# Summing all six groups of a learned edge layer on TensorE, two units to a matmul

### What does this kernel compute?

```python
xs = jnp.concatenate([x[edge_src, :8], x[edge_dst, :8]], axis=1)
xv = jnp.concatenate([x[edge_src, 8:].reshape(E, 8, 3), x[edge_dst, 8:].reshape(E, 8, 3)], axis=1)
h = 2.0 ** 0.5 * jax.nn.relu(emb @ W1 / 10.0 ** 0.5)
w = (h @ W2 / 16.0 ** 0.5).reshape(E, 7, MUL, MOUT)
wa_s, wb_s, wa_g, wb_g, wc, wd, we = [w[:, i] for i in range(7)]
s_out = PW_S * (einsum('eu,euw->ew', xs, wa_s) + INV_SQRT3 * einsum('eui,ei,euw->ew', xv, y1, wb_s))
g_out = PW_S * (einsum('eu,euw->ew', xs, wa_g) + INV_SQRT3 * einsum('eui,ei,euw->ew', xv, y1, wb_g))
v_out = PW_V * (INV_SQRT3 * einsum('eu,ek,euw->ewk', xs, y1, wc) + INV_SQRT3 * einsum('eui,euw->ewi', xv, wd) + einsum('eui,ea,iak,euw->ewk', xv, y2, W3J121, we))
edge_ftr = concat([GAIN * tanh(s_out), (GAIN * tanh(g_out)[:, :, None] * v_out).reshape(E, 24)], axis=1) * norm[:, None]
return jax.ops.segment_sum(edge_ftr, edge_dst, num_segments=N)
```

### Which lines change?

All six groups go into `prod_k`, by one VectorE instruction of 768 columns a tile, and the reduce is gone. TensorE sums two units side by side: 8 matmuls of 384 columns a quad instead of 16 of 128, two behind each tile's products, so that `p_r` ends with the sum over even units and the sum over odd units. ScalarE copies `p_r` in two instructions, even units to `out6`, odd units to `odd`; one VectorE addition of 2688 columns a chunk joins them. To make room the mask becomes bf16 and some weights move to other buffers.

```diff
@@ -1706,13 +1706,15 @@
                 starts = sb("starts", [P, CH, D])
                 zf = sb("zf", [P, D, CH])
                 msgf, msg = zf, starts
-                mask = sb("mask_l2", [P, D, CH])
+                mask = sb("mask_l2", [P, D, CH], BF16)
                 same0 = sb("same0", [P, 2])
-                prod = [sb(f"prod{b}", [P, 2, 4, M, 16]) for b in range(2)]
-                prod_k = [sb(f"prod_k{b}", [P, NG - 2, 4, 16, M]) for b in range(2)]
+                prod_k = [sb(f"prod_k{b}", [P, NG, 4, 16, M]) for b in range(2)]
                 zt = [t[:, NG * M * CH:NG * M * CH + 4 * P].bitcast(F16).rearrange("p (a c) -> p a c", a=2) for t in (agg, spread)]
-                ws = [sb(f"ws{k}", [P, 3 * KM], BF16) for k in range(2)]
-                wv = [sb(f"wv{k}", [P, 3 * KM], BF16) for k in range(2)]
+                odd = sb("odd", [P, NG, M, CH])
+                room_s = sq[:].rearrange("p j f -> p (j f)")[:, NG * M * CH:NG * M * CH + 3 * KM].bitcast(BF16)
+                room_v = stat[:].rearrange("p j f -> p (j f)")[:, 0:3 * KM].bitcast(BF16)
+                ws = [room_s[:, k * 3 * KM:(k + 1) * 3 * KM] for k in range(2)]
+                wv = [room_v[:, k * 3 * KM:(k + 1) * 3 * KM] for k in range(2)]
                 wx = sb("wx", [P, KM], BF16)
                 is_low = sb("is_low", [P, 1])
                 ident_h = sb("ident_h", [P, P], F16)
@@ -1722,7 +1724,7 @@
                         for t in (agg, sq[:].rearrange("p j f -> p (j f)"))]
                 p_z = ps("p_z", [P, 2, 4 * P], F16)
                 p_t = [ps(f"p_t{b}", [P, 2, 512]) for b in range(3)]
-                p_r = ps("p_r", [P, 4 * 4 * M])
+                p_r = ps("p_r", [P, NG * 4, 2, M])
                 rows_in = [signal(f"rows_in{b}") for b in range(2)]
                 rest_in = [signal(f"rest_in{b}") for b in range(2)]
                 starts_in = signal("starts_in")
@@ -1743,7 +1745,7 @@
                 t_used = signal("t_used")
                 red_made = signal("red_made")
                 red_out = signal("red_out")
-                res_done = signal("res_done")
+                odd_added = signal("odd_added")
                 th_done = signal("th_done")
                 s_msg = signal("s_msg")
                 msg_done = signal("msg_done")
@@ -1772,8 +1774,6 @@
                 def by_k(t):
                     return t.rearrange("p (g k w) -> p g k w", k=16, w=M)
 
-                def by_w(t):
-                    return t.rearrange("p (g w k) -> p g k w", k=16, w=M)
                 with nc.Block() as block:
                     plan = []
                     for r in (0, 32, 64):
...
@@ -1815,7 +1815,7 @@
                         link(V.tensor_scalar(is_low[:], is_low[:], 1.0 / LOW - 1.0, 1.0, ALU.mult, ALU.add))
                         v.wait_ge(s_in, at(s_in, 16 * len(plan)))
                         link(V.tensor_scalar(f_s[:, 2 * KM:], f_s[:, 2 * KM:], KAP * PW_V, None, ALU.mult))
-                        link(V.tensor_scalar(by_w(q_s[:, 0:2 * KM]), by_k(f_s[:, 0:2 * KM]), KAP * PW_S, None, ALU.mult))
+                        link(V.tensor_scalar(by_k(q_s[:, 0:2 * KM]), by_k(f_s[:, 0:2 * KM]), KAP * PW_S, None, ALU.mult))
                         link(V.scalar_tensor_tensor(by_k(q_s[:, 2 * KM:])[:, 0], by_k(f_p[:])[:, 0], KAP * PW_V * math.sqrt(1.5),
                                                     by_k(f_s[:, 2 * KM:])[:, 0], ALU.mult, ALU.add))
                         link(V.tensor_scalar(f_v[:], f_v[:], KAP * PW_V / math.sqrt(3.0), None, ALU.mult))
...
@@ -1928,21 +1928,21 @@
                                 pe.wait_ge(t_used, c * CH - 1 if tile == 0 else c * CH)
                             into = p_t[tile % 3]
                             lhs_s, lhs_v = (zt[q % 2][:, h, t * P:(t + 1) * P] for h in range(2))
-                            nc.tensor.matmul(into[:, 0, KM:4 * KM], lhs_s, ws[0][:], start=True, stop=False)
-                            nc.tensor.matmul(into[:, 0, KM:4 * KM], lhs_s, ws[1][:], start=False, stop=True)
-                            nc.tensor.matmul(into[:, 1, 0:3 * KM], lhs_v, wv[0][:], start=True, stop=False)
+                            nc.tensor.matmul(into[:, 0, KM:4 * KM], lhs_s, ws[0], start=True, stop=False)
+                            nc.tensor.matmul(into[:, 0, KM:4 * KM], lhs_s, ws[1], start=False, stop=True)
+                            nc.tensor.matmul(into[:, 1, 0:3 * KM], lhs_v, wv[0], start=True, stop=False)
                             nc.tensor.matmul(into[:, 1, 2 * KM:3 * KM], lhs_s, wx[:], start=False, stop=False)
-                            nc.tensor.matmul(into[:, 1, 0:3 * KM], lhs_v, wv[1][:], start=False, stop=True).then_inc(t_made, 1)
+                            nc.tensor.matmul(into[:, 1, 0:3 * KM], lhs_v, wv[1], start=False, stop=True).then_inc(t_made, 1)
 
                         def sums(c, q, part):
 
                             if part == 0:
                                 pe.wait_ge(t_used, c * CH + 4 * q + 4)
                                 pe.wait_ge(red_out, c * Q + q + 1)
-                            for k in range(4 * part, 4 * part + 4):
-                                last = nc.tensor.matmul(p_r[:], ident[:],
-                                                        prod_k[q % 2][:, :, :, k].rearrange("p g t w -> p (g t) w"),
-                                                        start=(k == 0), stop=(k == 15))
+                            for k in range(4 * part, 4 * part + 4, 2):
+                                last = nc.tensor.matmul(p_r[:].rearrange("p a k w -> p (a k w)"), ident[:],
+                                                        prod_k[q % 2][:, :, :, k:k + 2, :].rearrange("p g t k w -> p (g t) (k w)"),
+                                                        start=(k == 0), stop=(k == 14))
                             if part == 3:
                                 last.then_inc(red_made, 1)
 
@@ -1984,13 +1984,17 @@
                                 act.wait_ge(t_made, (c * Q + q - 1) * 4)
                             A.activation(zt[q % 2], p_z[:], ACT.Copy).then_inc(zt_ready, 1)
 
-                        def summed(c, b, q):
+                        def summed(c, b, q, first=False):
                             act.wait_ge(red_made, c * Q + q + 3)
-                            A.activation(out6[b][:, 2:6, :, 4 * q:4 * q + 4].rearrange("p g w t -> p g t w"),
-                                         p_r[:].rearrange("p (g t w) -> p g t w", g=4, t=4), ACT.Copy).then_inc(red_out, 1)
+                            if q == 0 and not first:
+                                act.wait_ge(odd_added, c)
+                            for k, dest in ((0, out6[b]), (1, odd[:])):
+                                last = A.activation(dest[:, :, :, 4 * q:4 * q + 4].rearrange("p g w t -> p g t w"),
+                                                    p_r[:, :, k, :].rearrange("p (g t) w -> p g t w", g=NG), ACT.Copy)
+                            last.then_inc(red_out, 1)
 
                         def tanhs(c, b):
-                            act.wait_ge(res_done, c + 1)
+                            act.wait_ge(odd_added, c + 1)
                             A.activation(out6[b][:, 0:2], out6[b][:, 0:2], ACT.Tanh).then_inc(th_done, 1)
 
                         def mask_half(c, half, column):
@@ -2085,10 +2089,9 @@
                                     j = 2 * q + half
                                     if half == 1:
                                         if q >= 1:
-                                            summed(c, b, q - 1)
+                                            summed(c, b, q - 1, first)
                                         elif before:
                                             summed(c - 1, 1 - b, Q - 1)
-                                            tanhs(c - 1, 1 - b)
                                     if more:
                                         if j in (0, 1):
                                             fill_mask_half(c + 1, j, first or second)
@@ -2101,6 +2104,8 @@
                                         if 20 <= j < 23:
                                             low(c + 1, 1 - b, j - 20)
                                     if before:
+                                        if j == 4:
+                                            tanhs(c - 1, 1 - b)
                                         if j in (7, 8):
                                             msg_mask_half(c - 1, j - 7)
                                         if j in (17, 18):
@@ -2197,18 +2202,15 @@
                             tile = 4 * q + t
                             v.wait_ge(t_made, c * CH + tile + 1)
                             all_banks = p_t[tile % 3][:].rearrange("p h n -> p (h n)")
-                            h_w = hid[b][:, tile, :].rearrange("p (a k) -> p a k", a=1).to_broadcast([P, 2 * M, 16])
```

(39 more changed lines are left out.)

### What did one profiled run look like?

The page is one execution under the profiler, slowest core; times in us unless marked ns, Lnnn a source line. Parts: engine busy times, 40 slices in busy tenths (PEclk is TensorE's granted clock), DMA queues, the critical chain, the costliest instruction groups (busy, mean ns, idle before and its releaser), DMA issues. The chain is left out here.

```text
span 16531.5 us, 207304 instructions
## 1 busy us (share of the span) xinstructions
PE 6471.2 (39%) x87940; PEld 5599.6 (34%) x87940; DVE 5409.5 (33%) x7114; ACT 2018.4 (12%) x2367; POOL 7504.0 (45%) x7346
## 2 busy tenths in 40 slices
PE   1000000000027777878200000055665665665749
PEld 0000000000017777778200000044554554554648
DVE  4545540000060101010132232244554554554711
ACT  0111100000000000000111111122222222222300
POOL 5777777777731111110577777633233223223140
PEclk6555555555558898989555555577877887787879
DMA  4545430000007786878111111100000000000049
GB/s 147 169 169 180 166 107 0 0 0 0 0 25 277 285 296 227 302 274 313 44 40 35 35 37 32 24 16 18 19 23 19 18 24 19 18 24 19 30 163 334
DMA packets 516127, 1623.08 MB, mean 98 GB/s; under 512 B 233433, under 2 KB 315537, under 8 KB 424145
## 3 DMA queue, kind: packets, MB, share of 16 engines
q1 hardware_dynamic: 259312, 1346.26, 22.1%
q0 software_dynamic: 234368, 154.18, 5.0%
q10 hardware_dynamic: 21600, 110.00, 1.7%
HBM read 1262.48 MB, written 352.41 MB: 98 GB/s over the span
## 5 line engine op out<-in xcount | busy, mean ns | idle before, releaser
L197 POOL DMA_INDIRECT z_l<-table,idx_l x1568 | 1484.5, 947 | 3238.5 <-DMA dir_p<-unit 2743.8
L1943 PE MATMUL p_r<-prod_k,ident 128*128 128x128 f32 x12544 | 1856.4, 290 | 1326.3 <-issue 581.1
L1943 PEld LDWEIGHTS p_r<-prod_k,ident 128*128 128x128 f32 x12544 | 1682.2, 201 | 1438.9 <-issue 1178.2
L855 POOL DMA_INDIRECT adj<-worth,sq x1568 | 1659.8, 1059 | 548.8 <-issue 512.8
L197 POOL DMA_INDIRECT g_l<-table_l,idx_l x1568 | 1662.1, 1060 | 525.7 <-issue 515.7
L197 POOL DMA_INDIRECT g_gat<-table,idx_gat x1568 | 1622.8, 1035 | 562.2 <-issue 544.0
L2202 DVE TENSOR_TENSOR prod<-p_t,h_l 128x256 f32<-128x256 f32 x1568 | 660.9, 422 | 2271.5 <-remote 1450.4
L1023 PE MATMUL p_cnt<-hi,lo 128*128 128x98 bf16 x1568 | 263.1, 262 | 2187.4 <-issue 1987.9
L2203 DVE TENSOR_TENSOR prod_k<-p_t,h_l 128x512 f32<-128x512 f32 x1568 | 1072.3, 684 | 0.0
L1023 PEld LDWEIGHTS p_cnt<-hi,lo 128*128 128x128 bf16 x1568 | 143.5, 122 | 2307.0 <-issue 2095.6
L1011 PE MATMUL p_h<-wd,emb_s 80*128 80x128 f32 x392 | 104.1, 443 | 2037.1 <-DMA emb_s<-in_emb_t 981.7
(11 more groups left out here) (486 smaller groups left out, 13179.8 us busy)
## 6 DMA issues: line engine op xcount, KB each, us to landing
cells_cheb<-adj SPq DMA_DIRECT2D x560, 1344.0 KB
adj<-zeros SPq DMA_DIRECT2D x28, 7056.0 KB
cells_l<-adj SPq DMA_DIRECT2D x140, 1344.0 KB
cells_cheb<-adj SPq DMA_DIRECT2D x56, 672.0 KB
gat_rows<-prod_gat ACTq DMA_DIRECT2D x28, 952.0 KB
g_l<-table_l,idx_l POOLq DMA_INDIRECT x1568
start_rows<-zeros SPq DMA_DIRECT2D x28, 896.0 KB
scanned_rows<-msg_l ACTq DMA_DIRECT2D x28, 896.0 KB
```

Source lines behind the costliest of these rows:

```text
L197: return pool.indirect_dma_start(out=dest, out_offset=None, in_=table_ap, in_offset=bass.IndirectOffsetOnAxis(ap=index, axis=0))
L855: pool.indirect_dma_start(out=adj, out_offset=bass.IndirectOffsetOnAxis(ap=cell[:, t:t + 1], axis=0), in_=worth_u[:, t:t + 1], in_offset=N ...
L1943: last = nc.tensor.matmul(p_r[:], ident[:], prod_k[q % 2][:, :, :, k].rearrange("p g t w -> p (g t) w"), start=(k == 0), stop=(k == 15))
```

### How fast was the old version?

| | |
|---|---|
| time, median of 3 (lowest to highest) | 16456.14 us (16449.11 to 16459.86) |
| the profiled execution: time, span | 16533.37 us, 16531.5 us |
| granted TensorE clock, whole span | 0.677 |
| busy: PE, PEld, DVE, ACT, POOL | 6471.2, 5599.6, 5409.5, 2018.4, 7504.0 us |
| the sums on TensorE (L1943), 12544 instructions in the group shown | 1856.4 us busy, 290 ns mean |
| the products on VectorE (L2202, L2203) | 660.9 and 1072.3 us busy |

### What was predicted before the run?

TensorE was taken to set the pace between gathers, its standstill in gathers staying. Terms: 612 + 118 - 280 - 112 - 40 = about +300 us, lowered to +240, so 16,700 us, range 16,500 to 16,880.

### Faster or slower?

Slower: a run takes 2.0% more time than it did.

| | kernel before | changed kernel |
|---|---|---|
| median (lowest to highest) | 16452.62 us (16444.9 to 16459.86) | 16777.72 us (16770.25 to 16799.85) |
| ratio, 95% interval | | 1.0198 [1.0186, 1.021] |
| PE, PEld busy | 6471.2, 5599.6 us | 6977.2, 5148.0 us |
| DVE, ACT busy | 5409.5, 2018.4 us | 4995.8, 2199.0 us |
| granted clock, whole span | 0.677 | 0.695 |

The changed kernel is 325 us slower, 2.0%. TensorE is busier by 506 us, VectorE freer by 414 us. A second comparison with the kernel before, on another chip, gave 1.022 [1.0203, 1.0237].

What follows compares the result with a forecast made beforehand.

Steps and rivals of the forecast that it cites:

- The price of a column: TensorE's sums: 2 x 384 columns for 4 x 128 cost 0.39 us more a tile, 22 us a chunk, 612 us in all.
- ScalarE's second copy: Between one quad's sums and the next's: two copies of `p_r` cost TensorE 0.3 us a quad, 118 us in all.
- The refund from VectorE: Outside the gathers: TensorE's waits for VectorE end, about 10 us of a chunk, 280 us, some lost clock included.
- Fewer instructions: At the gathers: half as many sums instructions let TensorE run some 4 us further into each, saving 112 us.
- stand still behind TensorE: During gathers, about 66 us a chunk: TensorE starts hardly any instruction, VectorE stands still behind it; that time stays.
- The strongest other side: Around gathers instruction delivery sets TensorE's pace: standstill cut 15 us a chunk, 420 us, to about 16,340 us; faster had 0.14.
- The final discount: On the whole sum: about +300 us lowered to a forecast of +240, the copy's price being trusted least.
- smaller waits: 1 or 2 us a chunk of further waits go, saving 40 us.

### Why was the prediction right, and which of its terms were off?

It said that the changed kernel would be slower, 16,700 us with a range of 16,500 to 16,880; it takes 16,778 us, 325 us more than before.

The main cause is the columns that TensorE's sums stream. Between the gathers TensorE sets this layer's pace, and its sums for one tile of edges grew from 4 x 128 to 2 x 384 columns: 0.89 to 1.29 us from their start to the next product. With the two added groups left out of the sums and all else of the change kept, the kernel took 0.9896 of the time before, against 1.0198 for the full change: the columns cost 504 us (535 by the 1.022 of the second comparison), more than the whole loss of 325, and without them the rest of the change is a gain of 1%.

- **The price of a column was right; how many tiles pay it was not.** 0.39 us a tile was predicted and 0.40 measured. But the prediction charged it to all 1568 tiles (612 us). About 8 of a chunk's 56 tiles are worked off while GpSimd gathers (88 matmul records at 11 a tile, the mean of 20 gathers), where TensorE stands most of the time anyway; if only the other 48 pay, an estimate is 0.40 x 48 x 28 = 538 us. The 504 us were measured in the opposite direction, by taking the columns away; TensorE then waits for VectorE again, which takes back a part: its sums waited 159 us for the products in that run, and 42 us in the changed kernel.
- **ScalarE's second copy is on the path, and was priced low.** Predicted 0.3 us a quad, 118 us in all; with the second copy left out, the wait at the turn of the quad went from 0.53 to 0.17 us, and the time fell by 142 us. There is one PSUM buffer for the sums, so the next quad's sums wait for both copies, and only the products of one tile (0.7 us) stand between them.
- **The refund from VectorE was too large.** Predicted: TensorE's waits for VectorE end, 280 us. Leaving the reduce out of the kernel before, with TensorE's work unchanged, gave back 184 us. The 280 came from one window of 20 us in which TensorE had dropped from 172 matmul records to 135, taken as two or three windows a chunk; in the run without the reduce 68 of 140 us of the waits for VectorE were still there (11,500 to 15,000 us), 52 of them right behind the scans that VectorE makes between the products. In the changed kernel itself TensorE was slowed enough that these waits nearly end: 42 us in the whole run, 188 before. The 184 us leave out what VectorE's shorter product instruction adds.
- **Fewer instructions help, by about what was said, but only partly in the way that was said.** Predicted 112 us, from TensorE running some 4 us further into each gather. With the same columns in twice as many matmuls, and one copy in both kernels, the time differed by 137 us. Both keep the same pace between gathers (8.7 us a quad), so it lies at the gathers: TensorE does 0.7 tiles more during one (8.1 for 7.4, means of 20 gathers) and 1.3 more in the 20 us after it, 2.0 tiles or some 4.4 us of the 4.9 that 137 us are for each chunk. By which path fewer instructions help there was not isolated.
- **VectorE does not only stand behind TensorE in a gather.** The prediction had it stand still behind TensorE; that reading was wrong, but entered no term of the sum, as the time was said to stay. In a gather of the changed kernel VectorE multiplied one tile 58 us after TensorE had made its products and 42 us after VectorE's own previous instruction, and TensorE waited for that (the rows are in the last section).
- **The strongest other side did not come.** It had the standstill cut by 15 us a chunk. A gather of 70 us gave TensorE 7.3 tiles before and 8.0 after; at 2.2 us a tile that is under 2 us, and the 137 us of the fewer matmuls, the time behind the gather included, are 4.9 us a chunk.
- **The final discount was the wrong way.** The terms summed to +298; the prediction went down to +240 because it trusted the price of the copy least. That price was too low, not too high. That the terms themselves came within 27 us of the measured +325 is partly luck: the columns were put some 100 us too dear (612 for 504) and the refund some 100 us too large (280 for 184).

The four measured parts, VectorE -184, half as many matmuls -137, columns +504, second copy +142, sum to +325, the measured difference. As the 504 are the distance from the kernel with the two groups left out of the sums to the changed one, what the sum tests is the other three: they are -179 together, and that kernel lay 177 us below the kernel before. The parts were taken from different kernels on another chip, with intervals of some 25 us each, so that the match is that close is partly luck, and by the second comparison's ratio the columns and the copy cost some 30 us more each; smaller waits, for which the prediction had put 40 us, were not measured by themselves.

### What carries over to other kernels?

Work taken off a nearly full engine was only worth its neighbour's waits here, while work put on the engine that sets the pace was paid wherever that engine set it: price both between the stalls, by the distance from one instruction's start to the next, not by busy shares (33% for VectorE and 39% for TensorE here). Sums over a short axis by an identity matmul cost their columns whatever the matmul's width (512 columns a tile took 0.89 us in four matmuls, 0.87 in two); widening the matmul saves instructions, not columns. And where a single PSUM accumulator must be emptied by another engine before the next sums begin, a further copy of it can come onto the path, as the 142 us show.

### What did the runs show of the hardware?

- **Gathers hold up TensorE and VectorE.** With 1 of a chunk's 56 indirect DMAs the kernel takes 15112 us (one run) for 16863, and the layer's sums 3568 us for 5181. In part of a gather TensorE's instructions start some 1.4 us apart, and in another part none starts. In the trace of the kernel before, a weight load and its matmul in a gather (start, duration, idle time before):

```profile
13506.73 0.29 PEld L1943 LDWEIGHTS p_r<-prod_k,ident 128*128 128x128 f32 x1 [2.51 <-issue]
...
13508.13 0.37 PE L1943 MATMUL p_r<-prod_k,ident 128*128 128x128 f32 x1 [2.43 <-issue]
```

  VectorE is held by itself, too. In a gather of the changed kernel TensorE had made a tile's products by 13567.07 us and VectorE had ended its previous instruction by 13582.66; the program has VectorE wait for nothing else there, and it multiplied them at 13625.10. TensorE's next tile, which waits for that, began at 13626.11:

```profile
13566.74 0.33 PE L1935 MATMUL p_t<-stat,spread 128*128 128x384 bf16 x1
...
13581.70 0.96 DVE L2206 TENSOR_TENSOR prod_k<-p_t,h_l 128x768 f32<-128x768 f32 x1 [15.19 <-remote]
...
13625.10 0.96 DVE L2206 TENSOR_TENSOR prod_k<-p_t,h_l 128x768 f32<-128x768 f32 x1 [42.44 <-remote]
...
13626.11 0.50 PE L1931 MATMUL p_t<-sq,agg 128*128 128x384 bf16 x1 [47.14 <-DVE prod_k L2206]
```

  Delays of this kind over 3 us add up to 63 us a gather (mean of 20; 68 in the kernel before), counted from the later of TensorE's products and VectorE's previous instruction; with one gather a chunk none was over 1.4 us. What holds the engines was not isolated. That the delivery of instructions suffers fits the runs (fewer instructions, more tiles in a gather). The number in a gather is no fixed stock either: 109 matmul records before, 88 after. The Trainium skill ("Runtime: NRT & Kernel Launch", "Instruction fetch mechanics") says that an engine's sequencer fetches its instructions by a DMA queue of its own, in blocks of 256, the cost of going from block to block mostly hidden. The trace agrees on the blocks: one of the changed kernel's two instruction queues moved 654 packets of 16 KiB, one for about 250 of TensorE's 163,336 matmuls and weight loads. Late blocks alone do not explain the standstill: in 10 of 20 gathers two such packets came 24 to 34 us after the gather's start, in 0.9 to 1.4 us each, and TensorE still stood from about the second of them until 6 to 9 us after the gather's end.
- **Four float32 matmuls cost hardly more than two of twice the width.** Four matmuls of 192 columns took 1.30 us (13674.99 to 13676.29 us), two of 384 took 1.29. The Trainium skill ("TensorE: Matmul & The Clock Gate", "Wait — 56ns, not 53.3ns?") puts a fixed 2.5 ns on each matmul at full clock; four more records would be an estimated 10 ns, and the trace agrees with its 0.01 us.
